# Attention stage: unsplit fp32 q, k and v, and the unmasked score block in banks of its own

## The edit

q, k, v and their weights stay whole fp32: one matmul where there were three, and no high or low parts; VectorE's rotation writes straight into the ring of q and k. The two masked 128 x 128 blocks of a group (with one limit table of 128 columns) go together to banks 2 to 5 and are clipped in two pieces of 1024 columns. The unmasked block (keys 0 to 127, queries 128 to 255) goes to banks 6 and 7 in two pairs of matmuls; ScalarE copies it to SBUF, GpSimd clips it there, and ScalarE takes its exponential one round later. What banks 0, 1, 6 and 7 held before is moved to banks 0 and 7, with new places in the order of the queues; the weighting waits for the unmasked exponential, and TensorE waits for the unmasked copy (`a_ur`) before it writes bank 7 again.

```diff
-            def low_half(r):
-                pool.wait_ge(a_hi, r + 1)
-                pool.tensor_tensor(slots(r, LO), rot[:, r % 2, :], slots(r, HI).bitcast(F32), ALU.subtract).then_inc(a_lo, 1)
+            def clip_unmasked(k):
+                pool.wait_ge(a_ur, k + 1)
+                pool.tensor_scalar(unmasked(k), unmasked(k), -CLIP, CLIP, ALU.max, ALU.min).then_inc(a_cu, 1)
 
...
+            def copy_unmasked(k):
+                act.wait_ge(a_su, 2 * k + 2)
+                if k >= 2:
+                    act.wait_ge(a_av, k - 1)
+                act.activation(unmasked(k), unmasked_banks(), ACT.Copy).then_inc(a_ur, 1)
+            def exp_unmasked(k):
+                act.wait_ge(a_cu, k + 1)
+                act.activation(unmasked(k), unmasked(k), ACT.Exp, scale=SCALE).then_inc(a_pu, 1)
+            def exp_diagonal(k, pair):
+                act.wait_ge(a_cl, 2 * k + pair + 1)
+                p = probs[:, k % 2, 0, 2 * pair:2 * pair + 2, :, :, :].rearrange("p q c i t -> p (q c i t)")
+                act.activation(p, p, ACT.Exp, scale=SCALE).then_inc(a_pd, 1)
 
...
             def rotate(r):
+                n = r // SIDES
                 dve.wait_ge(a_proj, r + 1)
-                if r >= 2:
-                    dve.wait_ge(a_lo, r - 1)
+                if n >= RING:
+                    dve.wait_ge(a_su, 2 * HALVES * (n - RING + 1))
                 at = C_TABQ if r % SIDES else C_TABK
-                dve.tensor_tensor(rot[:, r % 2, :].rearrange("p (k t) -> p k t", k=HALVES),
+                dve.tensor_tensor(slots(r),
                                   ps[:, project_bank(r), :].rearrange("p (k t) -> p k t", k=HALVES),
                                   cst[:, at:at + T].unsqueeze(1).broadcast_to([P, HALVES, T]), ALU.mult).then_inc(a_qk, 1)
 
...
-            def clip_first(k, pair):
+            diagonal_limits = cst[:, C_LIM:C_LIM + P].unsqueeze(1).broadcast_to([P, 8, P])
+            def clip_diagonal(k, pair):
                 if k >= 2 and pair == 0:
                     dve.wait_ge(a_av, k - 1)
-                dve.wait_ge(a_s, 3 * k + pair + 1)
-                dve.scalar_tensor_tensor(probs_first[:, k % 2, 2 * pair:2 * pair + 2, :, :].rearrange("p q i t -> p (q i) t"),
-                                         ps[:, 2 + 2 * pair:4 + 2 * pair, :].rearrange("p q (i t) -> p (q i) t", i=2), -CLIP, first_limits,
-                                         ALU.max, ALU.min).then_inc(a_cl, 1)
-            def clip_second(k):
-                dve.wait_ge(a_s, 3 * k + 3)
-                dve.scalar_tensor_tensor(probs_second[:, k % 2, :, :, :].rearrange("p q i t -> p q (i t)"), ps[:, 2:6, 0:T], -CLIP, second_limits,
+                dve.wait_ge(a_sd, 2 * k + pair + 1)
+                dve.scalar_tensor_tensor(probs[:, k % 2, 0, 2 * pair:2 * pair + 2, :, :, :].rearrange("p q c i t -> p (q c i) t"),
+                                         ps[:, 2 + 2 * pair:4 + 2 * pair, :].rearrange("p q (c t) -> p (q c) t", c=4), -CLIP, diagonal_limits,
                                          ALU.max, ALU.min).then_inc(a_cl, 1)
 
...
-                    for i, (w, xs) in enumerate(((wqkv_hi, axh), (wqkv_lo, axh), (wqkv_hi, axl))):
-                        mm = pe.matmul(ps[:, bank, half * T:(half + 1) * T], w[:, o:o + P], xs[:, par, toks], start=(i == 0), stop=(i == 2))
+                    mm = pe.matmul(ps[:, bank, half * T:(half + 1) * T], wqkv[:, o:o + P], ax[:, par, toks], start=True, stop=True)
                 mm.then_inc(a_proj, 1)
-            def values(t, par, members):
+            def values(t, par):
                 pe.wait_ge(a_x, t + 1)
-                pe.wait_ge(axl_ready, t + 1)
                 o = SIDES * HALVES * P
-                for n in members:
+                for n in range(TB):
                     toks = slice(n * P, (n + 1) * P)
-                    for i, (xs, w) in enumerate(((axh, wqkv_hi), (axl, wqkv_hi), (axh, wqkv_lo))):
-                        mm = pe.matmul(ps[:, 0, toks], xs[:, par, toks], w[:, o:o + P], start=(i == 0), stop=(i == 2))
-                if members[-1] == TB - 1:
-                    mm.then_inc(a_vdone, 1)
-            def scores(k, dst, keys, queries, signals):
+                    mm = pe.matmul(ps[:, turn_bank(t), toks], ax[:, par, toks], wqkv[:, o:o + P], start=True, stop=True)
+                mm.then_inc(a_vdone, 1)
+            def scores(k, bank, at, keys, queries, order):
                 ring, j = k // HALVES % RING, k % HALVES
-                for i, (kp, qp) in enumerate(((HI, HI), (HI, LO), (LO, HI))):
-                    for q in range(4):
-                        rows = slice(SLOT * q, SLOT * q + SLOT)
-                        at = QUERY + HALVES * j
-                        mm = pe.matmul(dst(q), dense[rows, ring, kp, KEY + j, keys], dense[rows, ring, qp, at:at + 2, queries],
-                                       start=(i == 0), stop=(i == 2))
-                        if i == 2 and q in signals:
-                            mm.then_inc(a_s, 1)
-            def first_scores(k):
-                pe.wait_ge(a_lo, SIDES * (k // HALVES) + 2 + k % HALVES)
+                for q in order:
+                    rows = slice(SLOT * q, SLOT * q + SLOT)
+                    qs = QUERY + HALVES * j
+                    cols = slice(at(q), at(q) + 2 * P)
+                    yield q, pe.matmul(ps[:, bank(q), cols].rearrange("p (i t) -> p i t", i=2), dense[rows, ring, KEY + j, keys],
+                                       dense[rows, ring, qs:qs + 2, queries], start=True, stop=True)
+            def diagonal_scores(k):
+                pe.wait_ge(a_qk, 5 if k == 0 else SIDES * (k // HALVES) + 2 + k % HALVES)
                 if k >= 1:
-                    pe.wait_ge(a_cl, 3 * k)
-                scores(k, lambda q: ps[:, 2 + q, :].rearrange("p (i t) -> p i t", i=2), slice(0, P), slice(0, T), (1, 3))
-            def second_scores(k):
-                pe.wait_ge(a_cl, 3 * k + 2)
-                scores(k, lambda q: ps[:, 2 + q, 0:T].rearrange("p (i t) -> p i t", i=2), slice(P, T), slice(P, T), (3,))
-            def weigh(t, par, w):
-                k, b = t * MACROS + w, w // 2
-                pe.wait_ge(a_p, 3 * k + 3)
+                    pe.wait_ge(a_cl, 2 * k)
+                low, high = slice(0, P), slice(P, T)
+                for _ in scores(k, lambda q: 2 + q, lambda q: 0, low, low, range(4)):
+                    pass
+                for q, mm in scores(k, lambda q: 2 + q, lambda q: T, high, high, range(4)):
+                    if q % 2:
+                        mm.then_inc(a_sd, 1)
+            def unmasked_scores(s, m):
+                k, n = (s - 1) * MACROS + m, SEQS * (s - 2) + m // 2
+                if k == 0:
+                    pe.wait_ge(a_qk, STEPS)
+                else:
+                    pe.wait_ge(a_ur, k)
+                if m == 0 and live(s):
+                    pe.wait_ge(a_x, s + 1)
+                if m == 1 and live(s):
+                    pe.wait_ge(a_vready, (s + 1) * 2)
+                if m == 1 and s == NT:
+                    pe.wait_ge(own_copied, 1)
+                if m == (2 if s < NT else 3) and live(s - 3):
+                    pe.wait_ge(g_hi, s - 2)
+                if m == 3 and s < NT and live(s - 3):
+                    pe.wait_ge(g_copied, s - 2)
+                if m % 2 == 0 and is_seq(n):
+                    pe.wait_ge(a_ftok, n + 1)
+                if m % 2 and is_seq(n):
+                    pe.wait_ge(resid3, n + 1)
+                unmasked_pair(k, 0)
+            def unmasked_pair(k, pair):
+                if pair:
+                    pe.wait_ge(a_su, 2 * k + 1)
+                for q, mm in scores(k, lambda q: 6 + q // 2, lambda q: q % 2 * T, slice(0, P), slice(P, T), (pair, 2 + pair)):
+                    if q >= 2:
+                        mm.then_inc(a_su, 1)
+            def weigh(k):
+                t, b, w = k // MACROS, k % MACROS // 2, k % 2
+                pe.wait_ge(a_vready, (t + 1) * 2)
+                pe.wait_ge(a_pd, 2 * k + 2)
+                pe.wait_ge(a_pu, k + 1)
                 if k > 0:
                     pe.wait_ge(a_ot, k)
                 for i in range(2):
-                    for part, probs in enumerate((probs_first, probs_second)):
+                    for part in range(2):
                         for q in range(4):
-                            mm = pe.matmul(ps[SLOT * q:SLOT * q + SLOT, 6, part * P:T],
-                                           vx[:, par, 2 * b + part, 4 * (w % 2) + q, i, :], probs[:, k % 2, q, i, :],
+                            p = probs[:, k % 2, 0, q, 1, i, :] if part else probs[:, k % 2, :, q, 0, i, :]
+                            mm = pe.matmul(ps[SLOT * q:SLOT * q + SLOT, 0, part * P:T], vx[:, t % 2, 2 * b + part, 4 * w + q, i, :], p,
                                            start=(i == 0 and part == 0), stop=(i == 1 and part == 1))
                 mm.then_inc(a_av, 1)
 
...
                     if live(s - 1):
```

(213 more changed lines are left out.)

129 lines of the change are left out of this document (35 added, 94 removed).

## What the kernel has to compute

```python
c_q = x @ W_DQ
Qc = (c_q @ W_UQ).reshape(B, S, N_HEADS, D_H).transpose(0, 2, 1, 3)
Qr = rope((c_q @ W_QR).reshape(B, S, N_HEADS, D_HR).transpose(0, 2, 1, 3))
c_kv = x @ W_DKV
Kc = (c_kv @ W_UK).reshape(B, S, N_HEADS, D_H).transpose(0, 2, 1, 3)
Kr = jnp.broadcast_to(rope((x @ W_KR)[:, None, :, :]), (B, N_HEADS, S, D_HR))
V = (c_kv @ W_UV).reshape(B, S, N_HEADS, D_H).transpose(0, 2, 1, 3)
scores = jnp.einsum('bhqd,bhkd->bhqk', jnp.concatenate([Qc, Qr], -1), jnp.concatenate([Kc, Kr], -1))
scores = jnp.clip(scores, -80.0, 80.0)
scores = jnp.where(causal, scores, -jnp.inf)
weights = jax.nn.softmax(scores / jnp.sqrt(jnp.float32(12)), axis=-1)
attn = jnp.einsum('bhqk,bhkd->bhqd', weights, V)
x = x + attn.transpose(0, 2, 1, 3).reshape(B, S, 128) @ W_O
```

## Baseline

| | PE | DVE | ACT | POOL |
|---|---|---|---|---|
| busy us of the span of 465.9 us (slowest core) | 396.4 | 338.1 | 258.5 | 172.6 |
| busy us from 275 to 300 us, in the attention stage | 23.50 | 19.04 | 16.50 | 13.97 |

### One profiled run, no edit

How to read it: one execution, slowest core, us unless ns; L and a number is a source line. 1 busy time by engine, 2 the same in 40 slices (tenths; PEclk the granted TensorE clock), 3 DMA queues, 4 the chain that set the end, 5 groups by cost and what they waited for, 6 DMA issues and landing times.

```text
span 465.9 us, 8851 instructions; the slowest of 8 cores (453.0 to 465.9 us)
## 1 busy us (share of the span) xinstructions
PE 396.4 (85%) x3323; PEld 276.1 (59%) x3323; DVE 338.1 (73%) x875; ACT 258.5 (55%) x418; POOL 172.6 (37%) x181
## 2 busy tenths in 40 slices
PE   3899999859999578788979889798898859999994
PEld 2566666548879555565657656576566545544441
DVE  4576677687896567698787958879498754477683
ACT  3566657623333356577575756767477662344454
POOL 1365536241112426262492743827426320000003
PEclk9999999989999759898998979989799996999999
DMA  7950000000000000000000000000000000000000
GB/s 208 329 189 1 1 1 1 1 0 1 1 2 1 0 1 2 0 1 3 1 1 3 1 1 1 1 4 1 2 1 1 1 2 0 0 1 1 0 1 23
DMA packets 3610, 9.25 MB, mean 20 GB/s; under 512 B 336, under 2 KB 2000, under 8 KB 3312
## 3 DMA queue, kind: packets, MB, share of 16 engines
q1 hardware_dynamic: 3568, 8.70, 6.0%
HBM read 8.43 MB, written 0.26 MB: 19 GB/s over the span
## 4 chain that ended last, share of the span: by engine, by line
PE 52%; DVE 25%; issue 11%; ACT 6%; POOL 3%; DMA 1%; DVEq 0%; POOLq 0%; SPq 0%; ACTq 0%
PE ps L1423 8%; PE ps L1397 7%; PE ps L1375 5%; PE ps L1478 5%; PE ps L1488 4%; DVE probs_first L1015 4%; DVE probs_second L1022 4%; PE ps L1386 3%; ACT xn L368 3%; PE ps L1257 3%; PE ps L1233 2%; PE ps L1234 2%; DVE search_halves L1177 2%; DVE fh L947 2%; PE ps L1466 2%
## 5 line engine op out<-in xcount | busy, mean ns | idle before, releaser
L528 POOL TENSOR_TENSOR dense<-rot,dense 128x512 fp32r<-128x512 f32 x48 | 61.5, 1284 | 111.6 <-ACT dense L694 111.4
L680 ACT ACTIVATE probs_first<-probs_first 128x1024 f32<-128x1024 f32 x64 | 67.7, 1059 | 43.8 <-DVE probs_first L1015 42.8
L1015 DVE SCALAR_TENSOR_TENSOR probs_first<-ps,cst 128x1024 f32<-128x1024 f32 x64 | 76.3, 1216 | 10.1 <-PE ps L1397 10.1
L1397 PE MATMUL ps<-dense 32*128 32x512 f32 (+1 forms) x768 | 53.6, 382 | 17.5 <-DVE probs_first L1015 9.5
L1022 DVE SCALAR_TENSOR_TENSOR probs_second<-ps,cst 128x1024 f32<-128x1024 f32 x32 | 39.2, 1225 | 31.4 <-PE ps L1397 30.3
L686 ACT ACTIVATE probs_second<-probs_second 128x1024 f32<-128x1024 f32 x32 | 33.9, 1059 | 33.6 <-DVE probs_second L1022 33.6
L1397 PEld LDWEIGHTS ps<-dense 32*128 32x128 f32 x768 | 32.6, 193 | 32.1 <-issue 16.5
L1423 PE MATMUL ps<-probs_first,vx 128*32 128x256 f32 x512 | 46.6, 440 | 0.8 <-ACT ot L772 0.8
L707 ACT ACTIVATE he<-ps,vec 128x512 f32<-128x512 f32 x32 | 22.0, 687 | 40.8 <-PE ps L1478 40.8
L335 POOL TENSOR_TENSOR rstd<-vareps,minus_half 128x4 f32<-128x4 f32 x24 | 24.5, 1020 | 44.6 <-DVE vareps L321 44.6
L694 ACT ACTIVATE dense<-rot 128x512 fp32r<-128x512 f32 x48 | 29.9, 622 | 10.4 <-DVE rot L987 10.1
(11 more groups left out here) (178 smaller groups left out, 893.4 us busy)
## 6 DMA issues: line engine op xcount, KB each, us to landing
w1s<-w_dram SPq DMA_DIRECT2D x1, 2048.0 KB, 11.9
w2s<-w_dram SPq DMA_DIRECT2D x1, 2048.0 KB, 17.5
fh<-ints_dram SPq DMA_DIRECT2D x1, 576.0 KB, 12.2
cst<-consts_dram SPq DMA_DIRECT2D x1, 513.5 KB, 5.8
x<-x_in SPq DMA_DIRECT2D x2, 256.0 KB, 5.1
wts<-weights_in_dram SPq DMA_DIRECT2D x1, 448.0 KB, 5.1
cst<-consts_dram SPq DMA_DIRECT2D x1, 320.0 KB, 6.5
out_dram<-yout SPq DMA_DIRECT2D x1, 256.0 KB, 2.3
```

What stands on the lines that cost most here:

```text
L528: pool.tensor_tensor(slots(r, LO), rot[:, r % 2, :], slots(r, HI).bitcast(F32), ALU.subtract).then_inc(a_lo, 1)
L680: act.activation(p, p, ACT.Exp, scale=12.0 ** -0.5).then_inc(a_p, 1)
L1015: dve.scalar_tensor_tensor(probs_first[:, k % 2, 2 * pair:2 * pair + 2, :, :].rearrange("p q i t -> p (q i) t"), ps[:, 2 + 2 * pair:4 + 2 ...
L1397: mm = pe.matmul(dst(q), dense[rows, ring, kp, KEY + j, keys], dense[rows, ring, qp, at:at + 2, queries], start=(i == 0), stop=(i == 2))
```

## Forecast, written ahead of the run

TensorE's own queue was to bound groups at about 6.3 to 6.5 us instead of 6.8; 32 groups give back 10 to 16 us, tile starts perhaps 3 us more, for 453 us, range 438 to 469.

## Timing with the edit

Slower: a run takes 2.9% more time than it did.

The changed kernel takes 481.57 us (median of 4 runs, 480.26 to 482.35) against 467.94 us for the kernel before: 1.029 times as long (95% interval 1.026 to 1.032). In the profiled execution (480.26 us) the slowest core spans 478.5 us.

A forecast was written before the change was run, and what follows sets the result against it.

The forecast's parts named there:

- GpSimd's new clip: Attention stage, unmasked block: GpSimd gains one clip per group, estimated at 1.5 to 2.5 us, and loses 1.5 subtractions.
- the ring: Attention stage, ScalarE and GpSimd: copy, clip and two exponentials in a ring stay under 6 us.
- TensorE's work per group: Attention stage: TensorE does not get less work; its sum per group stays near 5.8 to 6.2 us.
- Unsplit scores: TensorE, scores of a group: about 1.3 to 2.0 us unsplit against 1.62 us before.
- Projections: TensorE: an unsplit projection of two halves of 256 columns takes about 0.88 us against 0.81 us before.
- the new bound: Attention stage: TensorE's own queue limits groups to about 6.3 to 6.5 us instead of 6.8 us.
- The gain from the short loop through the banks: Masked blocks need one score round and two clips, cutting a 5.3 us loop; groups fall from 6.8 to 6.3-6.5 us.
- The 6.8 us a group: Starting pace before the change: 22 head groups in the 150 us from 225 to 375, 32 in all.
- The unsplit numbers: Whole fp32 products: projections about 0.88 against 0.81 us; removing the low-half step at tile starts gives perhaps 3 us.
- The stated way to the other side: GpSimd's clip costs 4 us or more, or unsplit scores lack overlap: 7.1 us a group, kernel 478 us; slower 0.13.

## Review

### Why the prediction was wrong

Forecast were 453 us and a faster kernel; measured were 481.57 us, slower than the 467.94 us before. The step that failed is the price of GpSimd's new clip, and with it two sums that the clip is part of: the ring of copy, clip, two exponentials and next copy, which ScalarE and GpSimd pass through once a group, and GpSimd's own queue.

**Main cause.** GpSimd's clip of the unmasked block was put at 1.5 to 2.5 us and takes 3.63 us for 1024 columns, and the groups in the middle of the stage follow each other by 7.3 us on all eight cores. With the clip cut to 64 columns (0.43 us; the copy ahead of it scaled by 1/1024) and every wait kept, the kernel took 447.43 us, 34.1 us less. That is the price of nearly the whole clip, not only of the part by which it was misjudged, and no run had a clip of 1.5 to 2.5 us. An estimate from the measured terms: with 2.5 us the ring would be 5.6 us and GpSimd's longest queue 6.7 us, about TensorE's own 6.6 us a group, and each of the last four groups, which stand in series with the clip, would be 1.1 to 2.1 us longer than with 64 columns, so the kernel would take 452 to 456 us. The price could have been bounded from the trace before:

```profile
L528 POOL TENSOR_TENSOR dense<-rot,dense 128x512 fp32r<-128x512 f32 x29 | 37.3, 1286 | 58.1 <-ACT dense L694 58.1
...
L346 POOL TENSOR_SCALAR xn<-x,moments,rstd 128x128 f32<-128x128 f32 x16 | 12.6, 800 | 0.4
```

A two-input subtraction of 512 columns took 1.28 us, and four norm pieces of 128 columns, 512 in all, took 3.14 us together, so 1024 columns would lie anywhere from 2.6 to 6.3 us. The estimate lay below both.

The Trainium skill, GPSIMD Engine Reference, section 4.1, names VectorE for elementwise work and calls GpSimd's one-input work "roughly line-rate". Here the one-input clip with two operations took 3.63 us on GpSimd against 1.22 us for VectorE's clip of as many columns from PSUM, so the choice of VectorE is borne out and the rate is not: the measurement decides.

**The ring "stays under 6 us".** It failed with the clip's estimate. Copy 1.01, clip 3.63, exponentials 1.06 and 1.05 make 6.75 us; slightly overlapped, 6.6 us were measured from clip to clip.

**Not in the sum: the rest of GpSimd's queue.** Twice a tile GpSimd also computes 1/sqrt (1.03 us) and four norms (3.13 us). 3.63 + 1.03 + 3.13 = 7.8 us is the length of those groups. With q, k and their weights declared fp32r, so that projections and scores went through TensorE in one pass, its busy time fell from 22.94 to 17.51 of 25 us, yet this step stayed at 7.8 us and the kernel at 478.2 us.

**Not in the sum: the end of the stage.** In the last four groups the weighting and the second unmasked scores lie in series with the clip, and groups take 8.8 to 9.9 us, where the kernel before needed 5.5 to 6.2 us: 38.2 against 23.5 us for the four, the largest single part of the loss against the kernel before. With the clip cut to 64 columns they took 5.9 to 6.7 us. Whether putting the second unmasked scores ahead of the weighting in TensorE's list would have done as much was not run.

**TensorE's work per group, put at 5.8 to 6.2 us.** Too low as well. Unsplit scores took 2.27 to 2.55 us (forecast 1.3 to 2.0), because the unmasked ones go in two pairs: with the unsplit numbers in the old banks, four row groups abreast throughout, the same scores took 1.85 us. Projections took 1.03 to 1.13 us (forecast 0.88, from two transposes of 128 columns in 0.44 us). With GpSimd out of the way TensorE was busy for all of 25 us, at 6.6 us a group. The forecast of 6.3 to 6.5 us for the new bound was thus near, but the changed kernel never reached it. The Trainium skill, FP8 and Floating Point Precision, section TensorE Precision Notes, has true fp32 at four passes through the array. The trace agrees in size: before the change the single passes of 256 columns started 0.11 to 0.12 us apart, four of them 0.44 to 0.48 us, and an unsplit half of a projection took 0.52 to 0.56 us.

**The gain from the short loop through the banks, 0.3 to 0.5 us a group.** The waits did go: TensorE waited for VectorE's clips of the scores for 7.5 of 175 us before (170 to 345 us on the slowest core), 9.6 us with the unsplit numbers in the old banks, and not at all with the new banks and the clip cut to 64 columns. The groups did not get shorter by it. From the sixth group to the 28th the old banks with unsplit numbers took 144.0 us and the new banks with the clip nearly free 144.5 us; TensorE's busy time rose from 159.4 to 175.0 of the 175 us, and the scores in pairs, 0.4 to 0.7 us more a group, account for an estimated 11 to 19 us of work there. The whole change without the clip's work is 20.2 us faster than the kernel before, at 0.959 of its time, but 13.7 us of that are the unsplit numbers, and the other 6.4 us lie at the start and the end of the stage. The 6.8 us a group from which the forecast counted was also an average that takes in the shorter last groups; those from the sixth to the 28th took 6.6 to 7.0 us, by core.

**The unsplit numbers.** They were charged with longer projections and credited with 3 us at the tile starts. Alone, in the kernel before, they gave 453.87 us, 13.7 us faster. TensorE's idle time at a tile's start fell from 1.59 to 0.61 us, and from 170 to 345 us the granted clock averaged 1.00 on the profiled core against 0.91 before. How much of the 13.7 us is the clock and how much the waits was not told apart. So even with the clip at its estimated price 453 us would have been partly luck: most of the gain would have come from this half of the change and little from the banks.

Taken one after another the steps are: unsplit products alone -13.7 us; the new banks and order with the clip nearly free another -6.4 us (453.87 to 447.43); the clip at full width +34.1 us. They add up to the measured loss by construction, so the sum proves nothing, and another order of the steps could divide it otherwise.

The stated way to the other side, a clip of 4 us or more or scores without overlap for 478 us, was nearly what came, with a clip of 3.63 us and scores that overlap only in pairs; slower was given 0.13.

### What to carry to other kernels

Before work moves to an idle engine, price that instruction on that engine from the nearest rows on both sides, add the rest of its queue in the same stretch, and add up the ring that goes through it: GpSimd, busy for 37% of the span before, became the bound with one instruction of 3.6 us per group. When a bound is suspected, cut it and its rival separately and together; an edit worth at most 3.4 us alone was worth 22.7 us once the other was gone. Look at the end of a stage too, where fewer other pieces cover a wait. When a change has two halves, run each alone: here one half brought 13.7 us without the other's cost.

### What the runs showed of the hardware that was not expected

- GpSimd's clip took 0.43 us for 64 columns and 3.63 us for 1024: 3.2 us for 960 columns, 3.3 ns each, so by these two sizes it is nearly all per column.
- Unsplit fp32 products, for all their longer matmuls, made the kernel before faster. Where the pieces are short, as in the values (128 columns), the unsplit form is not even longer: half a tile took 0.71 us against 0.81 us in three passes.
- With TensorE's work cut behind another bound its granted clock was lower (0.82 to 0.85 instead of 0.95 to 0.96 as the mean of a core), and its remaining matmuls were longer: those of the weighting, 256 columns each and unchanged by the edit, took 526 ns instead of 385 ns from 225 to 360 us.
- Four unmasked score matmuls in two pairs, with other work between, took 2 x 0.70 us, and eight diagonal ones, four row groups abreast, 1.15 us: work of half the columns took longer.
